# A GRU scan whose column groups give four rows of 32 features instead of two rows of 64

### What does this kernel compute?

```python
def _L3_cond_ref(initial_state, inputs, W_ih, W_hh, b_ih, b_hh):
    B, T, D = (16, 128, 256)
    def cell(h, x):
        gi = x @ W_ih + b_ih
        gh = h @ W_hh + b_hh
        i_r, i_z, i_n = jnp.split(gi, 3, axis=-1)
        h_r, h_z, h_n = jnp.split(gh, 3, axis=-1)
        r = jax.nn.sigmoid(i_r + h_r)
        z = jax.nn.sigmoid(i_z + h_z)
        n = jnp.tanh(i_n + r * h_n)
        h_new = (1.0 - z) * n + z * h
        return (h_new, h_new)
    xs = jnp.swapaxes(inputs, 0, 1)
    _, hs = jax.lax.scan(cell, initial_state, xs)
    return jnp.swapaxes(hs, 0, 1)

x = x + _L0_cond_ref(x, cond_2048, ...)
x = x + _L1_cond_ref(x, cond_2048[:, None, :], ...)
x = x + _L2_cond_ref(x, cond_2048, ...)
x = x + _L3_cond_ref(cond_2048, x, L3_cond_W_ih, L3_cond_W_hh, L3_cond_b_ih, L3_cond_b_hh)
```

### Which lines change?

Each column group now has four stationary columns: the state of the two batch rows in two of them, and zeros in the other two. Zeros lie in the `states` array on both sides of every state, and a shifted window (`first`) puts the state either into the rows of the first half or into those of the second. Each product of 64 weight columns becomes two of 32 (`half`), which add into the same four PSUM rows of 32 features. The injection changes from one selection matrix of 128 columns to small ones of four columns in each group (`picks`). All transposes of VectorE, and the sigmoid of z, then read 32 columns instead of 64. The set-up of the GRU, which runs between two head groups of the third layer, clears the whole of `states` and `picks`.

```diff
--- before.py
+++ after.py
@@ -71,8 +71,8 @@
         m = Mem()
         m.ps = ctx.enter_context(nc.psum_tensor("ps", [P, 8, 512], F32))
         m.X = sb("X", [P, B, D])
-        m.window = sb("window", [P, P + SLAB])
-        m.ident = m.window[:, 0:P]
+        m.ident = sb("ident", [P, P])[:]
+        m.picks = sb("picks", [P, (P // B + 1) * 2 * B])
         m.condT = sb("condT", [P, KT, B])
         m.mod1 = sb("mod1", [P, 2 * KT, B])
         m.ada = sb("ada", [P, 6 * KT, B])
@@ -1103,7 +1103,7 @@
             c.link(nc.gpsimd.memset(m.nhalf[:], -0.5))
             c.link(nc.gpsimd.memset(m.eps, EPS))
             pool.sem_inc(ident_s, 1)
-            c.link(nc.gpsimd.memset(m.window[:], 0.0))
+            c.link(nc.gpsimd.memset(m.ident, 0.0))
             c.link(nc.gpsimd.affine_select(out=m.ident, in_=m.ident, compare_op=ALU.not_equal, fill=1.0, base=0,
                                            pattern=[[-1, P]], channel_multiplier=1))
             pool.sem_inc(ident_s, 1)
@@ -1620,7 +1620,10 @@
 
 
 COLS = KT * B
-STRIDE = 16
+STRIDE = 2 * COLS * 3
+
+
+PAIRS = [(k, half) for k in range(KT) for half in range(KT)]
 
 
 class Recurrence:
@@ -1631,11 +1634,11 @@
 
     def __init__(self, m, sem):
         w = Space(m.cond_w)
-        self.states = w.take((N + 2) * STRIDE)
-        self.r_cols, self.z_rows = w.take(UNITS), w.take(UNITS)
-        self.thirds = w.take(3 * UNITS)
+        self.states = w.take((N + 3) * STRIDE)
+        self.r_cols, self.z_rows = w.take(SLAB), w.take(SLAB)
+        self.thirds = w.take(3 * SLAB)
         self.rz = w.take(3 * COLS)
-        self.z3 = w.take(3 * UNITS)
+        self.z3 = w.take(3 * SLAB)
         self.npre = w.take(3 * COLS)
         self.res = w.take(B * D)
         self.gi = m.gi[:].rearrange("p c (g f) -> p c g f", g=4)
@@ -1646,7 +1649,7 @@
          self.stored) = [sem("gru_" + n) for n in names]
         self.triples = lambda t: self.states[:, STRIDE * (t + 1):STRIDE * (t + 1) + 3 * COLS]
         self.triple = lambda t: self.triples(t).rearrange("p (c s) -> p c s", s=3)
-        self.bank = lambda g, t: m.ps[:, g + t % 2, 0:UNITS]
+        self.bank = lambda g, t: m.ps[:, g + t % 2, 0:SLAB]
 
 
 def gru_tensor(nc, pe, m, s, feed):
@@ -1670,24 +1673,30 @@
         if at == 0:
             pe.wait_ge(s.gi_s, 2 * (c + 1))
         for g, f in ((s.R, slice(0, 1)), (s.Z, slice(2, 4))):
-            mm = nc.tensor.matmul(m.ps[:, g + t % 2, 0:s.gi[:, c, f].free_size()], m.window[:, B * at:B * at + P],
-                                  s.gi[:, c, f], start=True, stop=False, skip_group_check=True)
+            for half in range(KT):
+                for j in range(QUADS):
+                    first = 2 * (SLAB * j + B * at) + B * (1 - half)
+                    mm = product(g, t, j, m.picks[:, first:first + COLS], s.gi[:, c, f, SLAB * half:SLAB * (half + 1)],
+                                 start=(half == 0), stop=False)
         mm.then_inc(s.injected, 1)
 
-    def product(g, t, j, state, w, **flags):
-        return nc.tensor.matmul(m.ps[SLAB * j:SLAB * j + B, g + t % 2, 0:w.free_size()], state, w,
+    def product(g, t, j, rows, w, **flags):
+
+        return nc.tensor.matmul(m.ps[SLAB * j:SLAB * j + COLS, g + t % 2, 0:w.free_size()], rows, w,
                                 tile_position=(0, SLAB * j), skip_group_check=True, **flags)
 
     def gates(t):
         if t > 0:
             pe.wait_ge(s.state_s, t)
-        state = s.triple(t).rearrange("p (b k) s -> p k b s", k=KT)
         for g, w_g, done in ((s.R, w_r, s.r_ps), (s.HID, w_h, s.h_ps), (s.Z, w_z, s.z_ps)):
             if g == s.Z:
                 pe.wait_ge(s.ni_turned, t + 1)
-            for k in range(KT):
+            for k, half in PAIRS:
+                first = STRIDE * (t + 1) + 3 * k + 1 - 3 * COLS * half
+                rows = s.states[:, first:first + 3 * (COLS - 1) * KT + 1:3 * KT]
                 for j in range(QUADS):
-                    mm = product(g, t, j, state[:, k, :, 1], w_g[:, k, j], start=(g == s.HID and k == 0), stop=(k == KT - 1))
+                    mm = product(g, t, j, rows, w_g[:, k, j, SLAB * half:SLAB * (half + 1)], start=(g == s.HID and k == half == 0),
+                                 stop=(k == half == KT - 1))
             mm.then_inc(done, 1)
 
     def residual():
@@ -1702,7 +1711,7 @@
     for part in range(2):
         for k in range(KT):
             block_share(0, part, k)
-    pe.wait_ge(s.set_s, 1)
+    pe.wait_ge(s.set_s, 3)
     pe.wait_ge(s.bias_s, 1)
     inject(0)
     for t in range(N):
@@ -1730,7 +1739,8 @@
 def gru_scalar(nc, act, m, s):
     for t in range(N):
         act.wait_ge(s.r_turned, t + 1)
-        nc.scalar.activation(s.rz.rearrange("p (c s) -> p c s", s=3)[:, :, 2], s.r_cols[:, 0:COLS], ACT.Sigmoid).then_inc(s.pair_s, 1)
+        nc.scalar.activation(s.rz.rearrange("p (b k s) -> p k b s", k=KT, s=3)[:, :, :, 2],
+                             s.r_cols[:, 0:COLS].rearrange("p (k b) -> p k b", k=KT), ACT.Sigmoid).then_inc(s.pair_s, 1)
         act.wait_ge(s.z_ps, t + 1)
         nc.scalar.activation(s.z_rows, s.bank(s.Z, t), ACT.Sigmoid).then_inc(s.z_rows_s, 1)
         act.wait_ge(s.npre_s, t + 1)
@@ -1742,22 +1752,30 @@
 
 def gru_set_up(nc, dve, m, s):
     v = nc.vector
-    v.memset(s.rz, 0.0)
+    slot = lambda x: x.rearrange("p (c s) -> p c s", s=3)
+    v.memset(m.picks[:], 0.0).then_inc(s.cleared, 1)
+    v.memset(s.states, 0.0).then_inc(s.cleared, 1)
+    v.memset(s.rz, 0.0).then_inc(s.cleared, 1)
     v.memset(s.z3, 0.0).then_inc(s.cleared, 1)
-    v.memset(s.states[:, 0:2 * STRIDE], 0.0).then_inc(s.cleared, 1)
-    dve.wait_ge(s.cleared, 2)
+    dve.wait_ge(s.cleared, 4)
+    v.tensor_copy(m.picks[:, 0:2 * P].rearrange("p (q x) -> p q x", x=2 * B)[:, :, B:2 * B],
+                  m.ident.rearrange("p (q b) -> p q b", b=B)).then_inc(s.set_s, 1)
+    v.memset(slot(s.rz)[:, :, 1], 1.0)
+    v.memset(slot(s.z3)[:, 0:COLS, 1], -1.0)
     dve.wait_ge(m.gru_loaded, 16 * GRU_LOADS)
-    v.memset(s.rz.rearrange("p (c s) -> p c s", s=3)[:, :, 1], 1.0)
-    v.transpose(s.thirds.rearrange("p (c k s) -> p k c s", k=KT, s=3)[:, :, :, 1], m.gi_bias[:, 1, 2 * UNITS:3 * UNITS])
-    v.memset(s.z3[:, 0:3 * COLS].rearrange("p (c s) -> p c s", s=3)[:, :, 1], -1.0)
+    for half in range(KT):
+        v.transpose(slot(s.thirds)[:, :, half * 2], m.gi_bias[:, 1, 2 * UNITS + SLAB * half:2 * UNITS + SLAB * (half + 1)]).then_inc(s.cleared, 1)
+    dve.wait_ge(s.cleared, 4 + KT)
+    v.tensor_copy(slot(s.thirds)[:, 0:COLS, 1].rearrange("p (b k) -> p b k", k=KT), slot(s.thirds)[:, 0:B, 0:3:2]).then_inc(s.set_s, 1)
     v.tensor_copy(s.triple(0)[:, :, 1], m.h0[:].rearrange("p b k -> p (b k)")).then_inc(s.set_s, 1)
+    dve.wait_ge(s.set_s, 3)
 
 
 def gru_vector(nc, dve, m, s):
     v = nc.vector
-    spread = lambda x: x.rearrange("p (c k) -> p k c", k=KT)
-    z_cols = s.z3.rearrange("p (c k s) -> p k c s", k=KT, s=3)[:, :, :, 2]
-    third = lambda i: s.thirds.rearrange("p (c k s) -> p k c s", k=KT, s=3)[:, :, :, i]
+    spread = lambda x: x.rearrange("p (c b k s) -> p c k b s", k=KT, b=B, s=3)
+    z_cols = spread(s.z3)[:, :, :, :, 2]
+    third = lambda i: spread(s.thirds)[:, :, :, :, i]
 
     def take_block(c, part):
 
@@ -1770,12 +1788,12 @@
     take_block(0, 1)
     for t in range(N):
         dve.wait_ge(s.injected, t + 1)
-        v.transpose(third(2), m.ps[:, s.Z + t % 2, UNITS:2 * UNITS]).then_inc(s.ni_turned, 1)
+        v.transpose(third(2), m.ps[:, s.Z + t % 2, SLAB:2 * SLAB]).then_inc(s.ni_turned, 1)
         c, at = divmod(t, STEPS)
         if c + 1 < BLOCKS and 10 <= at <= 11:
             take_block(c + 1, at - 10)
         dve.wait_ge(s.r_ps, t + 1)
-        v.transpose(spread(s.r_cols), s.bank(s.R, t)).then_inc(s.r_turned, 1)
+        v.transpose(s.r_cols, s.bank(s.R, t)).then_inc(s.r_turned, 1)
         dve.wait_ge(s.h_ps, t + 1)
         v.transpose(third(0), s.bank(s.HID, t)).then_inc(s.pair_s, 1)
         dve.wait_ge(s.pair_s, 2 * (t + 1))
```

### Where does the old version spend its time?

How to read it: one execution, slowest core, us unless ns; L and a number is a source line. 1 busy time by engine, 2 the same in 40 slices (tenths; PEclk the granted TensorE clock), 3 DMA queues, 4 the chain that set the end, 5 groups by cost and what they waited for, 6 DMA issues and landing times.

```text
span 447.0 us, 18721 instructions; the slowest of 8 cores (440.7 to 447.0 us)
## 1 busy us (share of the span) xinstructions
PE 392.9 (88%) x8408; PEld 307.2 (69%) x8408; DVE 269.8 (60%) x981; ACT 156.9 (35%) x609; POOL 34.0 (8%) x50
## 2 busy tenths in 40 slices
PE   7999995657779999988898998989989899898886
PEld 4686643344569988978776777767767677676764
DVE  6576325245153333323487787877878778787774
ACT  2255443544222323252333333333333333333332
POOL 6100005050011111101000000000000000000000
PEclk9799986979899999999999999999999999999998
DMA  6997009900000000000000000000000000000000
GB/s 158 269 236 226 2 2 255 284 24 0 1 1 2 0 2 1 1 1 0 3 5 4 4 4 5 3 4 6 3 4 4 5 3 5 5 3 4 5 3 26
DMA packets 12244, 17.63 MB, mean 39 GB/s; under 512 B 3075, under 2 KB 7555, under 8 KB 12164
## 3 DMA queue, kind: packets, MB, share of 16 engines
q1 hardware_dynamic: 11732, 16.24, 13.4%
q10 hardware_dynamic: 432, 0.20, 0.2%
HBM read 16.17 MB, written 0.26 MB: 37 GB/s over the span
## 4 chain that ended last, share of the span: by engine, by line
PE 57%; DVE 30%; issue 8%; ACT 3%; POOL 1%; POOLq 0%; DVEq 0%; ACTq 0%
PE ps L1678 15%; PE ps L1283 6%; DVE cond_w L1780 6%; DVE cond_w L1785 6%; DVE cond_w L1778 6%; DVE cond_w L1788 4%; PE ps L1673 4%; DVE cond_w L1783 4%; PE ps L381 4%; PE ps L1287 3%; PE ps L417 3%; PE ps L1330 2%; PE ps L432 2%; ACT work L762 2%; PE ps L1661 1%
## 5 line engine op out<-in xcount | busy, mean ns | idle before, releaser
L1678 PE MATMUL ps<-w_hh,cond_w 128*2 128x64 f32 x6144 | 109.5, 219 | 22.0 <-DVE cond_w L1788 17.1
L1678 PEld LDWEIGHTS ps<-w_hh,cond_w 128*2 128x2 f32 x6144 | 85.6, 85 | 46.4 <-DVE cond_w L1788 46.0
L1673 PE MATMUL ps<-gi,window 128*128 128x64 f32 (+1 forms) x512 | 91.2, 301 | 0.7 <-DVE gi L1765 0.7
L1673 PEld LDWEIGHTS ps<-gi,window 128*128 128x128 f32 x512 | 66.8, 190 | 17.3 <-issue 6.5
L1733 ACT ACTIVATE cond_w<-cond_w 128x4 f32<-128x4 f32 x128 | 26.5, 207 | 136.6 <-DVE cond_w L1778 136.6
L1778 DVE STREAM_TRANSPOSE cond_w<-ps 128x64 f32<-128x64 f32 x128 | 32.2, 252 | 35.3 <-PE ps L1678 35.1
L1773 DVE STREAM_TRANSPOSE cond_w<-ps 128x64 f32<-128x64 f32 x128 | 37.2, 291 | 2.5 <-PE ps L1673 0.9
L1780 DVE STREAM_TRANSPOSE cond_w<-ps 128x64 f32<-128x64 f32 x128 | 38.2, 298 | 0.0
L1785 DVE STREAM_TRANSPOSE cond_w<-cond_w 128x64 f32<-128x64 f32 x128 | 37.6, 294 | 0.1
L1283 PE MATMUL ps<-work,big 128*128 128x128 f32 x256 | 31.4, 283 | 0.0
L1737 ACT ACTIVATE cond_w<-cond_w 128x8 f32<-128x8 f32 x128 | 26.7, 209 | 13.1
(11 more groups left out here) (193 smaller groups left out, 457.6 us busy)
## 6 DMA issues: line engine op xcount, KB each, us to landing
big<-in_L_cond_qkv_w SPq DMA_DIRECT2D x8, 768.0 KB, 13.7
ring<-in_L_cond_out_w SPq DMA_DIRECT2D x1, 2048.0 KB, 13.3
ring<-in_L_cond_ffn_w SPq DMA_DIRECT2D x2, 1024.0 KB, 14.5
cond_w<-in_L_cond_ada_w SPq DMA_DIRECT2D x1, 1536.0 KB, 9.6
w_qkv<-in_L_cond_W_qkv SPq DMA_DIRECT2D x1, 768.0 KB, 8.5
w_ih<-in_L_cond_W_ih SPq DMA_DIRECT2D x1, 768.0 KB, 13.2
w_hh<-in_L_cond_W_hh SPq DMA_DIRECT2D x4, 192.0 KB, 8.5
cond_w<-in_L_cond_W_emb SPq DMA_DIRECT2D x1, 512.0 KB, 5.8
```

The costliest lines, as they stand in the source:

```text
L1673: mm = nc.tensor.matmul(m.ps[:, g + t % 2, 0:s.gi[:, c, f].free_size()], m.window[:, B * at:B * at + P], s.gi[:, c, f], start=True, stop=F ...
L1678: return nc.tensor.matmul(m.ps[SLAB * j:SLAB * j + B, g + t % 2, 0:w.free_size()], state, w, tile_position=(0, SLAB * j), skip_group_check ...
```

### How fast was the old version?

| | |
|---|---|
| time, median of 3 runs | 450.63 us (450.46 to 450.93) |
| profiled execution, its own time | 448.74 us |
| span of its slowest core, which the profile shows | 447.0 us |
| spans of the 8 cores | 440.7 to 447.0 us |
| busy: TensorE matmul, its weight loads | 392.9 us (88%), 307.2 us (69%) |
| busy: VectorE, ScalarE, GpSimd | 269.8 us (60%), 156.9 us (35%), 34.0 us (8%) |

### Did it help?

Slower: a run takes 56.9% more time than it did.

| | before | after |
|---|---|---|
| time, median of 4 runs | 450.54 us (448.73 to 450.93) | 705.79 us (705.36 to 707.38) |
| ratio, with its 95% interval | | 1.569 (1.564 to 1.575) |
| spans of the 8 cores in the profiled execution | 440.7 to 447.0 us | 693.9 to 702.9 us |
| mean granted clock of TensorE, by core | 0.965 to 0.981 | 0.657 to 0.677 |
| records of MATMUL and of LDWEIGHTS | 8408 and 8408 | 18136 and 18136 |

A forecast was written before the change was run, and what follows sets the result against it. The prediction took the GRU loop's serial chain, 128 steps of 1.74 us, as the bound. It summed 450.6 - 1.5 (shorter z path) + 2 (set-up delay) = 451 us, range 443 to 467.

The forecast's parts named there:

- two paths with hardly any slack, by r and tanh and by z: GRU loop step: both paths meet at the last scan, neither with more than about 0.04 us of slack; step 1.74 us.
- 24 rounds of 0.030 us would replace 12 of 0.057: Products with the state in each GRU step: 0.72 us instead of 0.68, so z comes 0.04 us later.
- 1.5 us faster: GRU loop: z path shorter by 0.005 to 0.015 us a step, 1 to 2 us in all, entered as 1.5.
- the transposes save 0.033 us each: VectorE transposes in the GRU step: 32 fewer columns at 1.04 ns each; two on the tanh path, one on z's.
- the set-up costs 3 us on VectorE, 2 of them as delay: GRU set-up amid the third layer: clearing 3144 columns of states takes about 3 us, 2 counted as delay.
- The slow side, 465 us: Products in the GRU step: if instructions limit the column groups, rounds stay nearer 0.035 us, z loses 0.15 us a step.

### Why was the prediction wrong?

**The main cause.** The changed loop is bound by the supply of instructions to TensorE. One float32 `matmul` is four instructions (two MATMUL, two LDWEIGHTS). The change doubled the products with the state and turned four records of injection, with their four weight loads, into 32 and 32, so that a step went from about 108 instructions to about 260. They arrive in blocks of 256, one each 3.46 to 4.00 us, which came to 68 to 70 instructions per us in each of four kernels that ran short. From the first record of the products to the last, a step took (696.9 - 223.9) / 127 = 3.72 us instead of (441.2 - 218.6) / 127 = 1.75 us; 127 x 1.97 = 250 us of the measured 255.

What shows it: with half of the products left out, injection as changed, the kernel took 528.9 us; with all of them at half their columns, which takes the same array work away but no instruction, 712.1 us. The kernel before with 48 tiny instructions more a step took 510.4 us, and with one matmul in their place, four instructions that keep TensorE as long, 449.7 us, beside 447.9 us without. By the two halves a step's instruction costs (705.8 - 528.9) / 128 / 96 = 14.4 ns, or 3.7 us for a block of 256. After the change TensorE's weight loads idled 124 times for want of instructions between 230 and 690 us, 184.5 us in all, as the waits of the changed kernel show (line, what ended the wait: us in total, times, longest us):

```profile
PEld ps L1685 <- issue: 184.5, 124, 2.6
```

The Trainium skill says of the stream in "Runtime: NRT & Kernel Launch", section "Instruction fetch mechanics", that it is refilled in 16 KiB blocks of 256 instructions, and that the cost of crossing a block is mostly hidden. The block agrees with the trace (16.4 KB a packet, 256 instructions between stalls). That the crossing is hidden fits the kernel before, at 61.4 instructions per us; after the change it does not hold, by the 184.5 us above.

The prediction went wrong, or right, in these steps:

**That two paths with hardly any slack, by r and tanh and by z, set the step.** It fits the kernel before, and the first step after, which ends before the first stall: its products start at 223.86 us and the next ones at 225.72, 1.86 us. From the next step on, where the first stall falls, it ceased to matter.

**That 24 rounds of 0.030 us would replace 12 of 0.057, 0.72 us for 0.68.** A round is one record in each of the four column groups. This is the step that failed. The bursts of four records showed how fast instructions that are there can start, and from them came a floor for the round; how fast they arrive over many steps was not asked, and the sum has no term for it. The profile before had the numbers: 16816 instructions in 66 packets, and a loop at 61.4 per us, within 12% of the 69.7 at which the changed loop was held.

The rounds were sized too small as well, as the first step shows, before and then after (start us, us, records):

```profile
218.58 0.87 PE L1678 MATMUL ps<-w_hh,cond_w 128*2 128x64 f32 x48
219.51 0.23 ACT L1735 ACTIVATE cond_w<-ps 128x64 f32<-128x64 f32 x1
...
223.86 1.04 PE L1685 MATMUL ps<-w_hh,cond_w 128*4 128x32 f32 x96
224.99 0.20 ACT L1745 ACTIVATE cond_w<-ps 128x32 f32<-128x32 f32 x1
```

Without the time of the last record the products took 0.85 us instead of 0.65, 0.036 us a round, and z's sigmoid started 1.13 us behind the first of them instead of 0.93: z came 0.20 us later, not 0.04. In the kernel with all products at half their columns the same 96 records took 1.03 us, so that here too their number counts and not their columns. This first step took 1.86 us, before the change 1.76; the same on all eight cores. By an estimate from this one step, a loop without stalls would have been about 128 x 0.10 = 13 us slower than before, and not 1.5 us faster.

**That the transposes save 0.033 us each.** Right for one, low for two: the mean went from 252 to 217, 298 to 242 and 294 to 237 ns. None of it reached the end.

**That the set-up costs 3 us on VectorE, 2 of them as delay.** The clear of `states` took 2.68 us, and the median over the cores of the first product's start moved from 215.1 to 218.1 us. The delay is not known as closely as that: with the set-up as before this start was at 213.6 us in the kernel with one matmul more a step and at 216.0 us in the one with twelve tiny matmuls (48 instructions) more.

**The slow side, 465 us, "if instructions, not columns, limit the groups".** It took each round at 0.035 us, and the first step measured 0.036, so that this was the right price as long as nothing stalls. It named instructions, with the wrong limit: how fast they start, instead of how fast they are supplied. At 3.7 us a block, 260 instructions a step give 3.75 us, and 220 + 128 x 3.75 = 700 us.

**The clock.** The granted clock of the loop fell to 0.55, mostly 1.2 GHz. It came behind the first stalls: it was 1.00 until 229 us, with stalls of 1.55 us already, and 0.50 in 230 to 240 us. That it did not set the time is shown by the kernel with 48 tiny instructions more (clock 0.99, 69.6 instructions per us) beside the changed one (0.55, 69.7). The Trainium skill's "TensorE: Matmul & The Clock Gate", section "Part 1: The HAM clock gate", says that the clock follows how busy TensorE has been, and is 1.2 or 2.4 GHz. The two levels agree with the windows of 0.50 and 1.00; that a busy TensorE gets its clock back does not show in the kernel with the injection by whole-array matmuls, at 0.50 with 50.00 of 50.00 us busy. The changed loop with its clock held at 2.4 GHz was not run.

### What carries over to other kernels?

Count TensorE's instructions per us of the loop before splitting matmuls into narrower ones: float32 costs four for each, and this chip supplied 68 to 70 per us to each core over a long unrolled loop, with all eight cores at work; one core alone was not run. The kernel before stood at 61, so that a split that keeps the array work equal had room for about 120 instructions a step and took 260. The sign in a profile is idle time of TensorE behind `issue` at equal distances in instructions (256), at places where no semaphore is waited for, while each instruction queue packet carries 16 KB.

### What did the runs show beyond that?

The blocks come one after the other. Over the loop of the changed kernel, between 230 and 690 us, the traces of the eight cores hold 993 distances from one restart to the next, and in each there is exactly one packet of instructions. It starts in the median 1.1 us behind the restart (nine of ten: 1.0 to 1.6), takes 0.9 to 1.5 us, and the next restart follows in the median 1.4 us behind its end (nine of ten: 1.25 to 1.55). So of the 3.7 us that a block took in the mean only about 1 us is transfer, which agrees with the queue's row: 1.3% of 16 x 702.9 us for 141 packets is 1.0 us each. What fills the 1.1 us ahead and the 1.4 us behind is open.

Stalls restart on a grid: the distances between restarts were 3.46, 3.73 or 4.00 us, 0.27 us apart, in 97 of 100 cases of the changed kernel (to 0.03 us), and in 82 of 100 of the kernel before with 48 tiny instructions more a step. What makes the grid is open.

A core can also stay at the low clock with TensorE busy all the time. With the injection by whole-array matmuls the clock was 0.50 and the busy time 339.86 of 340.00 us (300 to 640 us), and the kernel took 666.2 us with 212 instructions a step. Its mean step of 3.42 us is 62 instructions per us, below the supply; as TensorE did not idle, its own work at the low clock set it. With half of the products left out as well, cores of one and the same execution ran the same program in 444.7 us at 0.978 and in 581.0 us at 0.670. Why those cores did not return to 2.4 GHz is open.
